# A write to a scratch row after every four GpSimd transfers in a graph network on one core

### What is the reference?

```python
edge_index = jnp.stack([src, dst])
h = jnp.maximum(_layernorm(x), 0.0)
x = x + _L0_gnn_ref(h, edge_attr3_2x32, src, dst, ...)    # en = feat_src[src]; softmax over segments; sum by dst
h = jnp.maximum(_layernorm(x), 0.0)
x = x + _L1_gnn_ref(h, edge_index, 12500)                 # segment_sum(h[src], dst)
h = jnp.maximum(_layernorm(x), 0.0)
x = x + _L2_gnn_ref(h, edge_index, edge_attr_4, ...)      # h[src] times weights made per edge (256 by a matmul), summed by dst
h = jnp.maximum(_layernorm(x), 0.0)
x = x + _L3_gnn_ref(h, edge_index, ...)                   # attention by src
```

### What does the change do?

One row of 768 floats on one partition is set aside. `rest()` has GpSimd write zeros to it and wait until that is done. It is called ahead of every fourth transfer in three places: the gather of the first stage (for the first 26 of 49 pairs), the scatter `by_src` of the second stage, and `gather` of the second and third layers.

```diff
+        pause = sb(top, "pause", [1, 768])
...
+        resting = Chain(nc.gpsimd, K.own("rested"))
+
+        def rest():
+
+            resting.step(nc.gpsimd.memset(pause[:, :], 0.0))
...
                     for g in range(2 * CH):
+                        if g % 4 == 0 and p < EARLY + 4 + AHEAD * GROUPS // 8:
+                            rest()
                         if g % 8 == 0:
                             keep_step(p, g // 4)
                         pool.indirect_dma_start(en[s][:, g, :], None, tab_s0,
...
                     for n in range(r * CH, (r + 1) * CH):
+                        if n % 4 == 0:
+                            rest()
                         if n % CH and n % 4 == 0:
                             K.wait(pool, "pool", R.ranked, GROUPS * r + n % CH // 4)
                         pool.indirect_dma_start(by_src, bass.IndirectOffsetOnAxis(ap=pos_rest[:, n:n + 1], axis=0),
...
             def gather(pool, k, keep_step):
                 for g in range(CH):
+                    if g % 4 == 0:
+                        rest()
                     if g and g % 4 == 0:
                         keep_step(g // 4)
                     pool.indirect_dma_start(rows[k][:, g, :], None, tab_h,
```

### What did one profiled run look like?

How to read it: one execution, slowest core, us unless ns; L and a number is a source line. 1 busy time by engine, 2 the same in 40 slices (tenths; PEclk the granted TensorE clock), 3 DMA queues, 4 the chain that set the end, 5 groups by cost and what they waited for, 6 DMA issues and landing times. The chain is left out here.

```text
span 10648.3 us, 79154 instructions
## 1 busy us (share of the span) xinstructions
PE 3804.5 (36%) x22541; PEld 2398.3 (23%) x22737; DVE 6484.0 (61%) x10712; ACT 3498.9 (33%) x5142; POOL 7674.6 (72%) x7963
## 2 busy tenths in 40 slices
PE   3356000017764100047773788888830000000002
PEld 2345000015531000046661333333310000000002
DVE  8975999566665322234444999999930112188872
ACT  0025444225542011146661222222200122177750
POOL 4777777776772677777776777777767777777767
PEclk6568555558875555578886988988855555555555
DMA  7213776511122221111111111111120111144432
GB/s 271 58 43 107 248 255 235 165 59 60 61 72 79 74 85 27 25 28 28 26 28 35 31 28 31 28 31 29 30 24 13 47 43 43 39 130 140 142 114 53
DMA packets 485272, 816.34 MB, mean 77 GB/s; under 512 B 254245, under 2 KB 345782, under 8 KB 434278
## 3 DMA queue, kind: packets, MB, share of 16 engines
q10 hardware_dynamic: 81456, 447.20, 11.0%
q0 software_dynamic: 254464, 156.99, 8.5%
q1 hardware_dynamic: 148918, 207.08, 5.9%
HBM read 402.63 MB, written 407.16 MB: 76 GB/s over the span
## 5 line engine op out<-in xcount | busy, mean ns | idle before, releaser
L1675 POOL DMA_INDIRECT hs<-tab_h,idx x3136 | 2999.6, 957 | 983.9 <-issue 944.8
L1203 POOL DMA_INDIRECT en<-tab_s,idx x1568 | 1483.5, 946 | 569.2 <-issue 475.6
L2387 POOL DMA_INDIRECT rows_src<-out_rows,pos x784 | 766.5, 978 | 238.9 <-issue 238.9
L2398 POOL DMA_INDIRECT hs<-tab_h,idx x784 | 741.8, 946 | 238.9 <-issue 238.9
L1980 PE MATMUL tp_ps<-w_pair,x 128*128 128x512 f32 x1568 | 892.6, 652 | 5.4 <-DVE prod_b L2120 5.4
L698 DVE TENSOR_TENSOR fresh<-fresh,so_far 128x32 f32<-128x32 f32 x294 | 57.7, 196 | 1137.0 <-ACT fresh L1792 826.8
L1081 DVE SCALAR_TENSOR_TENSOR picked<-rank_ps,hot_hi 128x98 f32<-128x98 f32 x1568 | 312.0, 255 | 595.4 <-PE rank_ps L987 584.7
L2212 PE MATMUL turn<-ident,both 128*33 128x128 f32 x16 | 3.6, 421 | 1838.2 <-DVEq L2247 1838.2
L983 PE MATMUL rank_ps<-place_sb,hot_t 128*128 128x98 f32 x3136 | 639.1, 314 | 0.0
L789 DVE TENSOR_TENSOR_SCAN sheld<-skeep,sheld 128x1088 f32<-128x1088 f32 (+1 forms) x196 | 377.9, 1928 | 382.1 <-ACT sheld L781 381.8
L1461 POOL DMA_INDIRECT by_src<-ends_rest,pos_rest x464 | 449.5, 969 | 156.2 <-issue 151.2
(11 more groups left out here) (385 smaller groups left out, 14518.8 us busy)
## 6 DMA issues: line engine op xcount, KB each, us to landing
sums<-rows ACTq DMA_DIRECT2D x98, 1088.0 KB, 4.2
sums<-rows ACTq DMA_DIRECT2D x147, 512.0 KB
hs<-tab_h,idx POOLq DMA_INDIRECT x3920, 2.4
ev_rows<-zeros ACTq DMA_DIRECT2D x16, 3136.0 KB
en_rows<-en SPq DMA_DIRECT2D x49, 1024.0 KB
raw<-ev_rows ACTq DMA_DIRECT2D x49, 1024.0 KB, 4.9
en_back<-en_rows ACTq DMA_DIRECT2D x49, 1024.0 KB, 5.0
r<-in_edge_attr_2x ACTq DMA_DIRECT2D x49, 1024.0 KB
```

The source lines that it names most:

```text
L1203: pool.indirect_dma_start(en[s][:, g, :], None, tab_s0, bass.IndirectOffsetOnAxis(ap=idx[s][:, g:g + 1], axis=0)).then_inc(gathered[s], 16)
L1675: pool.indirect_dma_start(rows[k][:, g, :], None, tab_h, bass.IndirectOffsetOnAxis(ap=idx[k][:, g:g + 1], axis=0)).then_inc(gathered[k], 16)
L2387: pool.indirect_dma_start(rows_src, bass.IndirectOffsetOnAxis(ap=pos2[s][:, g:g + 1], axis=0), out_rows[s][:, g, :], None).then_inc(sent_r ...
L2398: pool.indirect_dma_start(rows[PTRS][s][:, g, :], None, tab_h3, bass.IndirectOffsetOnAxis(ap=idx[s][:, g:g + 1], axis=0)).then_inc(gathere ...
```

### How long did it take before?

| | before |
|---|---|
| time, median of three runs | 10,644.72 us |
| profiled execution, its own time | 10,650.09 us |
| its span | 10,648.3 us |
| GpSimd (POOL) busy | 7,674.6 us, 72% of the span, 7,963 instructions |
| VectorE (DVE) busy | 6,484.0 us, 61% |
| TensorE (PE) busy | 3,804.5 us, 36%; mean granted clock 0.65 of full speed |
| ScalarE (ACT) busy | 3,498.9 us, 33% |

### What was predicted before the run?

The prediction took GpSimd's train of transfers to bound the first stage and both gathering layers: 992 pauses x 0.9 us = 893 us on 10,645 us gives 11,538, rounded to 11,520 us; range 11,320 to 11,710 us, eight times in ten.

### What happened to the run time?

Change in run time: +6.8%.

The changed kernel takes 11,373.63 us (median of eight runs, 11,369.27 to 11,374.87 us); the kernel before, run beside it, took 10,644.33 us. The ratio is 1.0684, with a 95% interval of 1.0673 to 1.0696: 729 us slower. The profiled execution has a span of 11,370.9 us.

The account below looks back on a forecast made before the run.

Parts of the forecast that it names:

- GpSimd sets the pace in three of four places: First stage and the two gathering layers: GpSimd's transfers set the end, so 992 added writes lie on the path, 893 us.
- The second stage costs nothing: Second stage: GpSimd is off the path, empty from about 3,300 us, so its 116 writes fit into slack and cost nothing.
- TensorE's clock: First stage and gathering layers: a higher TensorE clock during pauses would not help, since TensorE is not what ends last.
- The way to the other side: If writes ran inside GpSimd's 0.31 us idle before each transfer, time would stay near 10,645 us; 0.67 us don't fit.
- 0.9 us for a pause: Each pause on GpSimd: about 0.67 us for writing 768 elements, then a wait, after which the next instruction starts 0.2 us later.
- the prediction's sum: 992 pauses on the path at 0.9 us make 893 us; 10,645 + 893 = 11,538 us, rounded to 11,520 us.

### Why was the prediction right, and where its sum was off?

The forecast was 11,520 us, with a range of 11,320 to 11,710 us; the kernel took 11,373.63 us. The path was right, and the cost of a pause was put about a fifth too high.

**The main cause.** GpSimd's own train of indirect transfers is what ends last in the first stage and in the two layers that gather rows, and each pause there (a write of 768 elements and the wait for it) lengthens it by its write. With the same pauses writing one element in place of 768 the kernel took 10,738.98 us in place of 11,373.63 us: 635 of the 729 us are the length of the write. Some 50 us more are holes: at 33 pauses 1.63 to 1.82 us stand between the write and the next transfer, where 0.27 us stand otherwise. What is left, 44 us, is near what a write of one element and its gap add (0.09 + 0.27 - 0.30 = 0.06 us, 60 us for 992), less some 10 us by which the transfers became shorter.

**GpSimd sets the pace in three of four places: right.** The prediction took this from a train that idled 0.31 us before each transfer and waited for almost nothing. After the change, the first stage ended 154.1 us later for 208 pauses (0.74 us each), the second layer took 292.2 us more for 392 (0.75 us) and the third 278.4 us more for 392 (0.71 us). The timeline of GpSimd alone gives nearly the same, 0.70 us a pause and the holes: 155, 295 and 295 us. So what was added to the train came out at its end; only the third layer came out some 16 us under it. The Trainium skill, Perfetto Trace Analysis, section "DMA Instruction — SWDGE (GPSIMD)", says that the end which the profiler shows for such a transfer is the end of descriptor generation, not of the data's movement. The trace agrees as far as it goes: in the kernel before, a transfer takes 946 ns on GpSimd with rows of 64 floats and 957 ns with rows of 32.

**The second stage costs nothing: right, and for the reason given.** Its 116 pauses alone gave 10,647.02 us against 10,648.3 us (ratio 1.0, 0.999 to 1.0009). With each of them tripled, 264 us of added work used up 183 us of GpSimd's 192 us of slack, and the kernel took 10,726.04 us, 78 us more.

**TensorE's clock gave nothing back.** The prediction held that a higher clock during the pauses would not help. That was not put to the test, as the clock did not rise: over the third layer the granted clock was 0.87 of full speed before and 0.83 after, both between the two levels of 1.2 and 2.4 GHz. TensorE had work for 1,617 of 1,997 us before and 1,631 of 2,274 us after. The two stretches (us, busy PE, PEld, DVE, ACT, POOL; clock, DMA, GB/s), of the kernel before and then of the changed one:

```profile
5762.00:7759.00 1997.00, 1617.11 (x4398) 715.49 (x4398) 1800.10 (x2809) 571.02 (x974) 1519.36 (x1568) 0.87 0.14 31
```

```profile
6209.00:8483.00 2274.00, 1631.49 (x4398) 728.57 (x4398) 1801.50 (x2811) 570.89 (x974) 1789.35 (x1959) 0.83 0.12 27
```

**The way to the other side, a write inside the 0.31 us of idle time, did not happen.** The write began with no idle time at all after the transfer before it, and 0.27 us of idle time came behind it instead. So the write was paid in full, and the wait was not paid on top of the old gap of 0.30 us, as the prediction had it: wait and gap together took 0.27 us.

**The term that was mis-sized: 0.9 us for a pause.** It was made of 0.67 us for the write, scaled from two other writes, and 0.2 us for the wait, added on top of the old gap and rounded up; the sum of 11,538 us that it gave was then rounded to 11,520 us. The write measured 0.73 us; the gap behind it measured 0.27 us and replaced the 0.30 us between transfers, so the net of write and wait is 0.70 us. To that come the holes, about 50 / 992 = 0.05 us a pause, which the prediction did not have. 992 x 0.75 = 744 us, against 729 us measured and 893 us in the prediction's sum; about 10 us of the difference to 744 are transfers of the gather that became a little shorter (2,999.6 us in all before, 2,989.6 us after). The wait is dearer than its net size says: with the same writes, but each waited for only four transfers later, the gap was 0.16 us, the holes were gone, and the kernel took 11,235.14 us, 138 us less.

**Open.** What a hole is. It stands after every 28th pause in the layers and every 24th in the first stage (once after 48), whether the write takes 0.73 or 0.09 us, and always before the first transfer of a chunk (in the first stage, of a pair of chunks). In each of the two layers the first hole comes 128 transfers after the train's start, and so it does in the first stage. So it does not go by time; nor does it go by the number of GpSimd's recorded instructions, which is 135 between two holes in the first stage, 158 or 161 in the second layer and 168 in the third. A count of transfers fits, but no run tests it. The Trainium skill, Runtime: NRT & Kernel Launch, section "Instruction fetch mechanics", says that engines stream their instructions in blocks and that crossing from one to the next is mostly hidden. The trace gives no sign that the holes are such fetches: it records when instructions were transferred, and in the changed kernel, for 17 of the 33 holes, no such transfer for any engine began in the 12 us before the hole or in it, and none ended in any hole.

### What carries over to other kernels?

Before work is put on an engine, find out whether that engine's instructions follow each other without real waits; if they do, expect what is added to be paid in full, however idle the engine looks (GpSimd was busy for only 72% of the span, and the third of a microsecond before each transfer did not take the writes). Where the engine waits at the end of a stage, additions are free up to that wait and paid beyond it: 116 pauses cost nothing, and 264 us of them cost 78 us against 192 us of slack. An engine's wait on its own write belongs at the place where the result is needed: moved behind four transfers, it gave back 138 us of 729.

### What did the runs show of the hardware that was not expected?

- The 0.30 us between two indirect transfers stand before a transfer and not behind one: a write behind a transfer starts at once (0.00 us). A transfer behind a write starts after 0.16 us, or 0.27 us if the write is waited for there, and a write behind a waited write after about 0.06 us.
- With a wait behind each write there were holes of 1.63 to 1.82 us at fixed distances, 112 transfers in the layers and 96 in the first stage (once 192), 33 in all; with the wait moved behind four transfers there were none.
- A write of 768 elements to one partition took 728 ns and one of a single element 89 ns, so 0.83 ns an element (639 ns / 767); 128 elements on each of 128 partitions took 194 ns in the kernel before, so 128 partitions took no longer than one: 89 ns + 127 x 0.83 ns is 194 ns.
